# Order of four ScalarE operations, and one TensorE wait, in the mixture-of-experts part of a decoder layer

### What does this kernel compute?

```python
logits = jnp.einsum('bmd,dnp->bmnp', x, phi)
dispatch = jax.nn.softmax(logits, axis=0)            # over the 64 sequences
combine = jax.nn.softmax(logits.reshape(bsz, m, n * p), axis=-1).reshape(bsz, m, n, p)
slots = jnp.einsum('bmd,bmnp->bnpd', x, dispatch)
y = jnp.einsum('bnpd,nde->bnpe', slots, W) + b[None, :, None, :]
out = jnp.einsum('bnpd,bmnp->bmd', y, combine)
...
x = _layernorm(x + _L0_ffn_ref(x, L0_ffn_phi, L0_ffn_W, L0_ffn_b), axis=-1)
```

### Which lines change?

In ScalarE's list, the dispatch exponential (with its wait for the shifted logits) moves behind `y_hi(y, 0)` and `slots_hi(s, 0)`. On TensorE, both `expert_pair` calls of a turn wait at their start for the first of the two halves of the quad's slot sums; for the first expert of each pair, the wait for the second half stands in front of the matmuls that read it.

```diff
             def expert_pair(y, half):
 
-                pe.wait_ge(sig["f_slots_lo"], DT * (y + 1))
+                pe.wait_ge(sig["f_slots_lo"], DT * y + 1)
                 if y % NQ == 0:
                     pe.wait_ge(sig["f_w_lo"], EC * (y // NQ + 1))
                 if 2 * y + half:
@@
                     mm(dst, f_pick[:, n:n + 1].broadcast_to([P, P]), f_bias_rows, start=True, stop=False)
                     for k in range(DT):
+                        if x_ == 0 and k:
+                            pe.wait_ge(sig["f_slots_lo"], DT * (y + 1))
                         for i, (a, p) in enumerate(PASSES):
@@
                     nc.scalar.activation(f_cT[:, turned % 2, HI], in4(b_cT[:, :]), COPY).then_inc(sig["f_cT_hi"], 1)
-                if d is not None:
-                    act.wait_ge(sig["f_d_shifted"], d + 1)
-                    nc.scalar.activation(flat(f_d), flat(f_d), EXP).then_inc(sig["f_d_exp"], 1)
                 if y is not None:
                     y_hi(y, 0)
                 if s is not None:
                     slots_hi(s, 0)
+                if d is not None:
+                    act.wait_ge(sig["f_d_shifted"], d + 1)
+                    nc.scalar.activation(flat(f_d), flat(f_d), EXP).then_inc(sig["f_d_exp"], 1)
                 if e is not None:
                     act.wait_ge(sig["f_e_shifted"], e + 1)
```

### Where does the old version spend its time?

One profiled execution on the slowest core, in us unless ns is written; L12 is line 12 of the kernel. 1 busy time (PEld: TensorE's weight loads), 2 busy tenths in 40 slices (PEclk: granted clock), 3 DMA queues, 4 the chain that ended last, 5 costly groups with the idle time before them and its releaser, 6 DMA issues.

```text
span 4314.2 us, 152273 instructions
## 1 busy us (share of the span) xinstructions
PE 3821.4 (89%) x50434; PEld 3098.8 (72%) x50434; DVE 3479.8 (81%) x10793; ACT 3451.7 (80%) x11325; POOL 2528.1 (59%) x2138
## 2 busy tenths in 40 slices
PE   4888888888888888887569999999999999999986
PEld 3566666666666666665368888888888888888865
DVE  4777777777777777777468888888888888888888
ACT  4988888888888898888457777777777777777765
POOL 1344444444444444445477777777777777777743
PEclk9999999999999999999689999999999999999998
DMA  1222222222222222222354444444444444444334
GB/s 54 71 69 75 66 72 70 68 75 66 75 69 66 75 66 78 66 67 72 93 157 143 141 143 143 149 138 146 139 148 140 146 145 142 145 139 146 113 106 142
DMA packets 544669, 456.00 MB, mean 106 GB/s; under 512 B 45696, under 2 KB 535936, under 8 KB 544256
## 3 DMA queue, kind: packets, MB, share of 16 engines
q1 hardware_dynamic: 544256, 450.28, 34.0%
HBM read 391.38 MB, written 33.55 MB: 98 GB/s over the span
## 4 chain that ended last, share of the span: by engine, by line
PE 42%; ACT 18%; issue 15%; DVE 13%; POOL 7%; ACTq 2%; DVEq 1%; SPq 1%; DMA 1%; POOLq 0%
PE bank_score_b L693 10%; ACT arena L795 7%; PE bank_turn L720 6%; PE bank_score_a L706 5%; ACT arena L804 4%; PE bank_value L594 3%; PE bank_score_s L745 3%; PE bank_score_b L690 2%; PE bank_turn L505 2%; PE bank_score_s L538 2%; PE bank_turn L514 2%; PE bank_score_a L555 2%; DVE arena L1328 2%; POOL arena L1494 2%; ACT arena L813 2%
## 5 line engine op out<-in xcount | busy, mean ns | idle before, releaser
L693 PE MATMUL bank_score_b<-arena 128*128 128x256 f16 x6144 | 819.6, 275 | 0.0
L795 ACT ACTIVATE arena<-arena 128x128 f32<-128x128 f32 x2048 | 798.7, 409 | 2.6 <-DVE arena L1059 2.4
L1445 POOL TENSOR_TENSOR arena<-arena 128x512 f32<-128x512 f32 x256 | 266.7, 1042 | 802.7 <-DVE arena L1093 802.6
L693 PEld LDWEIGHTS bank_score_b<-arena 128*128 128x128 f16 x6144 | 604.5, 98 | 69.9
L1035 DVE TENSOR_TENSOR arena<-bank_turn,arena 128x256 f16<-128x256 f32 (+3 forms) x704 | 331.5, 492 | 219.8 <-ACT arena L783 219.4
L783 ACT ACTIVATE arena<-bank_turn 128x256 f16<-128x256 f32 (+3 forms) x704 | 303.6, 444 | 217.8 <-PE bank_turn L505 121.9
L927 ACT ACTIVATE arena<-bank_score_b 128x512 f16<-128x512 f32 x512 | 303.3, 592 | 212.9 <-PE bank_score_b L693 212.7
L1328 DVE TENSOR_TENSOR arena<-bank_score_b,arena 128x512 f16<-128x512 f32 x512 | 351.2, 686 | 135.4 <-ACT arena L927 129.4
L706 PE MATMUL bank_score_a<-arena 128*128 128x128 f16 x6144 | 432.2, 221 | 5.0 <-POOL arena L1518 2.5
L720 PE MATMUL bank_turn<-arena 128*128 128x128 f16 x6144 | 395.7, 222 | 41.5 <-DVE arena L1237 29.0
L795 ACT ACTIVATION_READ_ACCUMULATOR arena<-arena (+1 forms) x2048 | 427.3, 209 | 0.0
(11 more groups left out here) (138 smaller groups left out, 11891.9 us busy)
## 6 DMA issues: line engine op xcount, KB each, us to landing
arena<-scratch_x2T SPq DMA_DIRECT2D x256, 512.0 KB, 4.7
arena<-scratch_x_parts SPq DMA_DIRECT2D x256, 512.0 KB, 3.9
arena<-in_mask_dram SPq DMA_DIRECT2D x256, 256.0 KB, 2.9
arena<-arena SPq DMA_DIRECT2D x1536, 16.0 KB, 1.8
arena<-in_x_dram SPq DMA_DIRECT2D x128, 128.0 KB, 2.8
arena<-in_w_ffn_dram SPq DMA_DIRECT2D x64, 256.0 KB, 4.2
arena<-in_ctx_dram SPq DMA_DIRECT2D x64, 128.0 KB, 2.6
scratch_x<-arena SPq DMA_DIRECT2D x64, 128.0 KB, 1.8
```

Source lines behind the costliest of these rows:

```text
L693: last = mm(dst, f_slT[:, y % 2, a, k, x_].rearrange("p b s -> p (b s)"), f_w[:, slot, p, k, x_, :], start=False, stop=k == DT - 1 and i == 2)
L795: last = nc.scalar.activation(c_prob[:, r, :], c_prob[:, r, :], ACT.Exp, bias=c_negmax[:, r:r + 1], scale=-1.0, accum_out=one(c_sum[:, st. ...
```

### How long did it take before?

| what | value |
|---|---|
| time, median of 3 runs | 4309.92 us (4307.01 to 4313.04) |
| the profiled execution | 4315.96 us, span 4314.2 us |
| busy of the span | PE 89%, DVE 81%, ACT 80%, POOL 59% |
| busy in 2200 to 4200 us (expert part) | PE 96%, DVE 86%, ACT 78%, POOL 76% |
| granted TensorE clock | 0.951 in the mean; 0.99 from 2200 to 3200 us and full to 4200 us |

### What was expected?

TensorE was taken to nearly bound the expert loop at 8.03 us a turn; the new chain makes 8.08, 13 us over 256 turns, plus 5 at chunk ends: 4310 + 18 = 4328 us, between 4280 and 4365.

### Faster or slower?

Change in run time: +1.3%.

| what | before | after |
|---|---|---|
| time, median of 4 runs | 4311.07 us (4307.01 to 4313.04) | 4367.20 us (4365.56 to 4370.03) |
| ratio to before | 1 | 1.0132 (1.0115 to 1.015) |
| profiled execution, span | 4315.96 us, 4314.2 us | 4365.56 us, 4363.7 us |
| busy of the span | PE 89%, DVE 81%, ACT 80%, POOL 59% | PE 88%, DVE 78%, ACT 78%, POOL 58% |
| busy in 2200 to 4200 us | PE 96%, DVE 86%, ACT 78%, POOL 76% | PE 96%, DVE 81%, ACT 75%, POOL 74% |

What follows compares the result with a forecast made beforehand.

Steps and rivals of the forecast that it cites:

- a chain of waits that closes from one turn of the expert loop to the next: Expert loop, first matmul through slot eviction, exponential, GpSimd and second row eviction to next matmul: 7.93 us, 8.08 with VectorE's second slot half.
- the last slot half (0.60 us) off the head of the turn: Head of `expert_pair(y, 0)`: no longer waits for the last slot eviction, which ends 0.60 us after the row eviction.
- the difference of two turn lengths, 8.08 less 8.03, +0.05 us: Expert loop: each turn grows from 8.03 to 8.08 us, +0.05 us on 256 turns, 13 us.
- The hand-off from VectorE to the matmul: End of the turn's chain, from VectorE's part of the second row eviction to the next matmul: 0.06 us.
- The hand-offs at the exponential: Around the dispatch exponential: about 0.49 us from slot eviction to it, an estimate, and 0.04 from it to GpSimd's scaling.
- The wait in the middle of the product: TensorE reaches VectorE's second slot half after about 0.45 us, which ends 0.60 later than the row part: some 0.15 us added.
- VectorE's extra work around the chunk ends: VectorE's extra work around each chunk's end starts a little later: 5 us put on it.
- The other side named in the prediction: Expert loop closes about 0.2 us shorter, turns run at TensorE's own 7.85 us: 46 us go, 4264 us; faster 0.26.

### Why the direction was right and the size was not

The prediction was 4328 us, between 4280 and 4365; the kernel took 4367.2 (4311.1 before), on the forecast side but outside the range. The prediction had summed a chain of waits that closes from one turn of the expert loop to the next, found it a little longer than the turn before, and multiplied the difference by 256 turns.

**The main cause, forecast and shown.** With the exponential behind the slot eviction, a chain closes from the first matmul of a turn to that of the next: product and slot sums, slot eviction, exponential, GpSimd's scaling, upper dispatch part (ScalarE's float16 copy of the scaled dispatch weights), combine exponentials, second row eviction (that of experts 2 and 3), VectorE's lower part of it, matmul. It takes 8.12 us in the trace after; TensorE alone needs 7.72. With the combine exponentials put in front of the upper dispatch part, so that ScalarE does them while GpSimd scales, and the dispatch exponential left where the change put it, the kernel took 4267.6 us and turns of 7.76; with the exponential one place further forward, in front of the slot eviction, 4268.9 us and 7.83. Both ways of shortening the chain give back all 56 us and 42 to 44 more.

**Where the extra waiting comes from.** ScalarE works its list in order. The expert product that the second row eviction reads is complete about 1.2 us before that eviction starts; the wait is for the operations in front of it. The Trainium skill, "PSUM — Partial Sum Buffer", section "Engine vs sequencer instructions", says that the queues of ScalarE, VectorE and GpSimd are strictly first in, first out; by that the order of the list alone can lengthen a turn, and the traces agree: exchanging the upper dispatch part and the combine exponentials took about 100 us off.

**The other half of the change helps.** The change also moves TensorE's wait for the second half of the slot sums from the head of the expert products into the first product. The prediction credited this with taking the last slot half (0.60 us) off the head of the turn. With this half of the change alone the kernel took 4282.5 us, 0.9935 of before; with the new ScalarE order alone it took 4473.5 us. So in the changed kernel it hides 106 of the 162 us that the new ScalarE order costs.

**The step that failed: the difference of two turn lengths, 8.08 less 8.03, +0.05 us, where 8.13 less 7.96, +0.17, was measured.** The mechanism was right and this term was mis-sized. Both ends were off, and both errors made the loss look smaller.
- The turn before was taken as 8.03 us, from 249 dispatch exponentials counted between 2200 and 4200 us. But the first one of the loop starts at 2215.6 us, so the 249 lie in 1984 us: 7.97. In the steady chunks (16 turns in 127.4 us) it is 7.96. The 0.07 is worth 18 us over 256 turns.
- The chain was summed to 8.08 us and takes 8.13 in the mean of steady turns: 13 us. The hand-off from VectorE to the matmul was taken as 0.06, from a row where the second slot half ended the wait; behind the row part it is 0.14. The hand-offs at the exponential add 0.03. The wait in the middle of the product costs 0.07, not 0.15, which takes 0.08 of that back.
- On top of even turns, 5 us were forecast for VectorE's extra work around the chunk ends. A chunk takes 130.75 us, 0.7 more than 16 × 8.13, about 10 us in all. But nearly all of it (0.65) lies in the four turns in which ScalarE also converts expert weights (8.43, 8.24, 8.24 and 8.26 us); the chunk end adds 0.06.
- A term was missing: when no logits are left to compute, near the end of the loop, the kernel before ran turns of 7.53 us; the chain doesn't contain the logits, so the changed kernel stays at 8.13. The 16 turns that include the first of these lose 6.8 us, 3.5 more than in another chunk.

Together 13 + 5 forecast, and 18 + 13 + 5 + 3.5 on top: 57.5 us in this rough account, against 57.1 between the first and the last combine operation of the two traces and 56 between the medians.

**The range.** Its upper end left 37 us above the forecast for all errors together, 0.14 us a turn; the errors, all to one side, came to 39. A turn length enters 256 times: 0.1 us in it is 26 us, more than the whole forecast effect. The other side named in the prediction, hand-offs that overlap more than added up, didn't happen; they were longer. Its figure for TensorE's own turn there, 7.85 us, was too high as well: 7.72 was measured.

### What carries over to other kernels?

In a pipelined loop, sum the chain from an instruction to itself one turn later, through every list in order, and compare it with the busiest engine's own turn. The longer of the two set the turn here (a chain summed to 8.58 us gave turns of 8.56, one of 8.12 gave 8.17, and TensorE's own 7.72 gave 7.76; with a chain of 7.45, only just shorter than 7.72, the turns were 7.83), and an operation moved behind a result of the same turn may close such a chain. Take the length of the present turn between two equal events inside the steady part, not from a count over a window, since each 0.1 us counts once a turn. When a wait has to stay, put work that is ready anyway (here the combine exponentials) in front of it.

### What did the runs show that was not expected?

- TensorE's idle time in the rows didn't show the loss. At the first matmuls of the experts it was 63.8 us before and 58.5 after in 2000 us, and TensorE's busy share stayed at 96% while turns became 0.21 us longer. The records of successive matmuls overlap, and so they cover waits. The four transposes at the end of a turn stand in the records with 0.61 us, but where TensorE didn't wait behind them (with the combine exponentials moved forward) the next turn's first matmul started 0.44 us after the first of them. In the changed kernel it started after 0.79 in the mean of 208 turns, 0.49 before. So of 0.35 us of waiting the records show 0.16 to 0.18. The turn length and the waits of the other engines showed it.
- The four turns of a chunk in which ScalarE also converts expert weights stand out more in the kernel before than in the changed one. Before, TensorE's turn behind each of ScalarE's four conversions in a chunk was 0.4 to 0.6 us longer than 7.72. After, every turn was 8.13 already, and these came to 8.24, one of the four to 8.42. TensorE never made up for a late turn: the turns of 7.07 us that stand in ScalarE's intervals are only ScalarE catching up.
